# A pre-norm transformer block with a Walsh-Hadamard transform: a new order of output projection and butterflies, and more weight buffers

### What is the reference?

```python
def fwht(x):                        # along the last axis, n = 8192
    h = 1
    while h < n:
        xb = x.reshape(-1, n // (2 * h), 2, h)
        a = xb[:, :, 0, :]
        b = xb[:, :, 1, :]
        x = jnp.stack([a + b, a - b], axis=2).reshape(-1, n)
        h *= 2
    return x / sqrt(n)

x = query                                        # (4, 2048, 2048) float32
# causal attention, 16 heads of 128
y = layernorm(x)
q, k, v = y @ w_q + b_q, y @ w_k + b_k, y @ w_v + b_v
x = x + softmax(mask(q k^T / sqrt(128))) v @ w_o + b_o
# gated feed-forward, hidden size 8192
y = layernorm(x)
hidden = fwht(silu(y @ W1.T) * (y @ W3.T))
x = x + hidden @ W2.T
```

### What was edited?

The `wo` buffers are placed before attention, and their loads no longer wait for its end. The output projection runs the first half of the tokens through all 16 column blocks, then residual and spill of that half, then the second half; each column block of `wo` is loaded twice. Distance 32 of the butterfly is done block by block inside the loop from block 32 on; the pairs of distances 1 to 16 of blocks 0 to 31 go into a queue from which up to five are taken per block, in order, as long as the front pair's inputs are there; the rest follows the loop, then all of blocks 32 to 63. The buffers of `w2t` become four, and their loads wait for the end of the butterflies and of the loop rather than for the Hadamard matmuls.

```diff
+        ar.alloc("wo_s", NDC * 128 * 2 * 4)         
...
-        preset(["wo0", "wo1", "wo2", "wo3", "oT_w", "x1_w", "xres0", "xres1"])
-        ar.alloc("wo_s", NDC * 128 * 2 * 4, side="top")
+        preset(["oT_w", "x1_w", "xres0", "xres1"])
...
-        for doc in range(16):
-            buf = doc % 4
-            W_wo = emit("gpsimd", ...)
-            for j in range(2):
-                bank = (doc * 2 + j) % 2
+        for j in range(2):
+            for doc in range(16):
+                buf = (j * 16 + doc) % 4
+                W_wo = emit("gpsimd", ...)
+                bank = doc % 2
...
-        for tc in range(NQC):
-                w = [("S", S_oproj_done)] if doc == 0 and tc == 0 else []
+            for tc in range(j * 4, j * 4 + 4):
+                    w = [("S", S_need)] if doc == 0 else []
...
             if hb == 31:
-                emit_bfly(list(range(0, 32)), [1, 2, 4, 8, 16])
-        emit_bfly(list(range(32, 64)), [1, 2, 4, 8, 16])
-        V_h64_done = emit_bfly(list(range(0, 64)), [32])
+                bf_pending = bfly_pairs(0, 32, [1, 2, 4, 8, 16])
+            if hb >= 32:
+                emit_one_bfly(hb - 32, 32)
+                drained = 0
+                while (bf_pending and drained < 5 and
+                       bf_pending[0][0] + bf_pending[0][1] <= hb - 32):
+                    emit_one_bfly(*bf_pending.pop(0))
+                    drained += 1
+        while bf_pending:
+            emit_one_bfly(*bf_pending.pop(0))
+        for i, dd in bfly_pairs(32, 64, [1, 2, 4, 8, 16]):
+            emit_one_bfly(i, dd)
+        V_h64_done = cnt["V"]
...
+        preset(["colh0", "colh1", "colh2", "colh3"])
+        ar.alloc("colbuf", 4 * 32 * 128 * 2, side="top")
...
-        preset(["colh0", "colh1", "o2T", "outb0", "outb1"])
-        ar.alloc("colbuf", 2 * 32 * 128 * 2, side="top")
+        preset(["o2T", "outb0", "outb1"])
...
-                        waits=g_wait(f"colh{hbuf % 2}"), inc=f"Lch{hbuf % 2}", n=16)
+                        waits=g_wait(f"colh{hbuf}"), inc=f"Lch{hbuf}", n=16)
```

More of the change, by code:

```diff
@@ L299, in build_nc @@
         pt_guard = None
+        ar.alloc("wo_s", NDC * 128 * 2 * 4)
+        wo_all = aview("wo_s", BF16, NDC * 128 * 4)
+        wo_sv = [wo_all[:, i * NDC * 128:(i + 1) * NDC * 128] for i in range(4)]
         ar.alloc("attnT", NDC * TQ * 2)
@@ L528, in build_nc @@
         ar.free("xlnT"); ar.free("bvb"); ar.free("recip"); ar.free("rb")
-        preset(["wo0", "wo1", "wo2", "wo3", "oT_w", "x1_w", "xres0", "xres1"])
-        ar.alloc("wo_s", NDC * 128 * 2 * 4, side="top")
-        wo_all = aview("wo_s", BF16, NDC * 128 * 4)
-        wo_sv = [wo_all[:, i * NDC * 128:(i + 1) * NDC * 128] for i in range(4)]
+        preset(["oT_w", "x1_w", "xres0", "xres1"])
         ar.alloc("oT", NDC * TQ * 2, side="top")
@@ L536, in build_nc @@
         wo_src = wo_h.rearrange("(hc p) n -> p hc n", p=128)
-        for doc in range(16):
-            buf = doc % 4
[L540 to L544, removed]
-            for j in range(2):
-                bank = (doc * 2 + j) % 2
+        ar.alloc("x1", NQC * D * 4)
+        x1 = aview("x1", F32, NQC * D)
+        ar.alloc("xres0", D * 4, side="top"); ar.alloc("xres1", D * 4, side="top")
+        xres = [aview("xres0", F32, D), aview("xres1", F32, D)]
+        V_x1 = [None] * NQC
+        wo_src2 = wo_h.rearrange("(hc p) n -> p hc n", p=128)
+        S_oev = {}
+        for j in range(2):
+            for doc in range(16):
+                buf = (j * 16 + doc) % 4
+                W_wo = emit("gpsimd",
+                            lambda e, _b=buf, _doc=doc: e.dma_start(
+                                out=wo_sv[_b][:, :].rearrange("p (hc n) -> p hc n", hc=NDC),
+                                in_=wo_src2[:, :, _doc * 128:(_doc + 1) * 128]),
+                            waits=g_wait(f"wo{buf}"), inc=f"Wo{buf}", n=16)
+                bank = doc % 2
                 T_o = None
@@ new lines, in build_nc @@
+                S_oev[(j, doc)] = emit(
+                    "scalar",
+                    lambda e, _b=bank, _doc=doc, _j=j: e.activation(
+                        out=oT[:, _doc * TQ + _j * 512:_doc * TQ + (_j + 1) * 512],
+                        in_=pf(_b)[:, :], func=AF.Identity, bias=bo_s[:, _doc:_doc + 1]),
+                    waits=[("T", T_o)] + (g_wait("oT_w") if doc == 0 and j == 0 else []),
+                    inc="S")
+                g_set(f"pbank{bank}", "S", S_oev[(j, doc)])
@@ new lines, in build_nc @@
+            for tc in range(j * 4, j * 4 + 4):
+                L_xr = emit("sync",
+                            lambda e, _tc=tc: e.dma_start(
+                                out=xres[_tc % 2][:, :],
+                                in_=x_h[_tc * 128:(_tc + 1) * 128, :]),
+                            waits=g_wait(f"xres{tc % 2}"), inc=f"Lxe{tc % 2}", n=16)
+                T_tr = None
+                S_need = S_oev[(j, 15)]
+                for doc in range(16):
+                    bank = 6 + doc // 8
+                    slot = doc % 8
+                    w = [("S", S_need)] if doc == 0 else []
+                    if doc in (0, 8):
+                        w += g_wait(f"pbank{bank}")
+                    T_tr = emit("tensor",
+                                lambda e, _b=bank, _s=slot, _doc=doc, _tc=tc: e.transpose(
+                                    pbf(_b)[:, _s * 128:(_s + 1) * 128],
+                                    oT[:, _doc * TQ + _tc * 128:_doc * TQ + (_tc + 1) * 128],
+                                    identb[:, :]),
+                                waits=w, inc="T")
+                V_as = None
+                for dseg in range(4):
+                    bank = 6 + dseg // 2
+                    off = (dseg % 2) * 512
+                    V_as = emit("vector",
+                                lambda e, _b=bank, _o=off, _tc=tc, _d=dseg: e.tensor_tensor(
+                                    out=x1[:, _tc * D + _d * 512:_tc * D + (_d + 1) * 512],
+                                    in0=xres[_tc % 2][:, _d * 512:(_d + 1) * 512],
+                                    in1=pbf(_b)[:, _o:_o + 512], op=ALU.add),
+                                waits=[("T", T_tr), (f"Lxe{tc % 2}", L_xr)] +
+                                      (g_wait("x1_w") if tc == 0 and dseg == 0 else []),
+                                inc="V")
+                g_set("pbank6", "V", V_as)
+                g_set("pbank7", "V", V_as)
+                g_set(f"xres{tc % 2}", "V", V_as)
+                V_x1[tc] = V_as
+                emit("sync",
+                     lambda e, _tc=tc: e.dma_start(
+                         out=x1_hbm[_tc * 128:(_tc + 1) * 128, :],
+                         in_=x1[:, _tc * D:(_tc + 1) * D]),
+                     waits=[("V", V_as)], inc="SX", n=16)
@@ L616, in build_nc @@
         ST_x1 = cnt["SX"]
         ar.free("wo_s"); ar.free("oT"); ar.free("attnT")
+        ar.free("xres0"); ar.free("xres1")
         preset(["xsq0", "xsq1", "xln0", "xln1", "xln2T_w"])
@@ L654, in build_nc, with bfly_pairs, emit_one_bfly @@
         slot_last_v = {}
-        def emit_bfly(indices, dists):
+        def bfly_pairs(lo, hi, dists):
+            out = []
             for dd in dists:
-                for i0 in range(indices[0], indices[-1] + 1, 2 * dd):
+                for i0 in range(lo, hi, 2 * dd):
                     for i in range(i0, i0 + dd):
[L660 to L675, removed]
+                        out.append((i, dd))
+            return out
+        def emit_one_bfly(i, dd):
+            a_s, b_s = loc[i], loc[i + dd]
+            f_s = bf_state["spare"]
+            V1 = emit("vector",
+                      lambda e, _a=a_s, _b=b_s, _f=f_s: e.tensor_tensor(
+                          out=hslot(_f, 0, TQ), in0=hslot(_a, 0, TQ),
+                          in1=hslot(_b, 0, TQ), op=ALU.add),
+                      inc="V")
+            V2 = emit("vector",
+                      lambda e, _a=a_s, _b=b_s: e.tensor_tensor(
+                          out=hslot(_a, 0, TQ), in0=hslot(_a, 0, TQ),
+                          in1=hslot(_b, 0, TQ), op=ALU.subtract),
+                      inc="V")
+            slot_last_v[f_s] = V1
+            slot_last_v[a_s] = V2
+            loc[i], loc[i + dd], bf_state["spare"] = f_s, a_s, b_s
+        bf_pending = []
         for hb in range(NHB):
@@ L731, in build_nc @@
             if hb == 31:
-                emit_bfly(list(range(0, 32)), [1, 2, 4, 8, 16])
-        emit_bfly(list(range(32, 64)), [1, 2, 4, 8, 16])
-        V_h64_done = emit_bfly(list(range(0, 64)), [32])
+                bf_pending = bfly_pairs(0, 32, [1, 2, 4, 8, 16])
[11 more added lines that the diff above has]
+        V_h64_done = cnt["V"]
         ar.free("w1_s"); ar.free("w3_s"); ar.free("silu0"); ar.free("silu1")
         ar.free("xln2T")
+        preset(["colh0", "colh1", "colh2", "colh3"])
+        ar.alloc("colbuf", 4 * 32 * 128 * 2, side="top")
+        colb_all = aview("colbuf", BF16, 4 * 32 * 128)
```

(16 more changed lines are left out.)

### What does the profiler show before the change?

How to read it: one execution, slowest core, us unless ns; L and a number is a source line. 1 busy time by engine, 2 the same in 40 slices (tenths; PEclk the granted TensorE clock), 3 DMA queues, 4 the chain that set the end, 5 groups by cost and what they waited for, 6 DMA issues and landing times.

```text
span 3883.8 us, 33704 instructions; the slowest of 8 cores (3850.6 to 3883.8 us)
## 1 busy us (share of the span) xinstructions
PE 2679.9 (69%) x12416; PEld 1216.3 (31%) x12416; DVE 948.2 (24%) x1347; ACT 541.9 (14%) x660; POOL 299.9 (8%) x237
## 2 busy tenths in 40 slices
PE   0148678687876978841699993599970567756774
PEld 0124324142341424321244441244430123322332
DVE  4623141321413223015200007400038400000001
ACT  1113031222312223101000000000000600000000
POOL 0000000000000000100111110011100011111110
PEclk9998889798987989875799997799985688878987
DMA  3230202202022020741578884388840099999996
GB/s 125 80 51 1 33 6 28 33 1 33 1 33 33 1 33 1 85 122 54 52 68 76 77 77 42 33 76 76 76 44 0 4 107 95 101 125 122 95 100 119
DMA packets 619916, 225.08 MB, mean 58 GB/s; under 512 B 562288, under 2 KB 611440, under 8 KB 613616
## 3 DMA queue, kind: packets, MB, share of 16 engines
q0 software_dynamic: 610064, 168.31, 44.0%
q1 hardware_dynamic: 9696, 54.62, 4.1%
HBM read 374.43 MB, written 16.78 MB: 101 GB/s over the span
## 4 chain that ended last, share of the span: by engine, by line
PE 59%; DMA 18%; DVE 17%; issue 3%; ACT 2%; DVEq 1%; POOL 0%; SPq 0%; ACTq 0%; POOLq 0%
PE pfd L704 11%; PE pfd L697 11%; DMA arena<-w2t 10%; PE pfd L797 8%; PE pfd L341 6%; PE pfd L392 6%; DMA arena<-wk 4%; PE pfd L428 4%; PE pfd L436 3%; DVE arena L663 3%; DVE arena L668 3%; PE pfd L555 3%; PE pfd L368 3%; DVE arena L500 3%; PE pfd L451 3%
## 5 line engine op out<-in xcount | busy, mean ns | idle before, releaser
L704 PE MATMUL pfd<-arena 128*128 128x512 bf16 x2048 | 779.8, 381 | 111.1 <-DVE arena L721 102.0
L697 PE MATMUL pfd<-arena 128*128 128x512 bf16 x2048 | 779.7, 381 | 10.3 <-DMA arena<-w1t 10.3
L797 PE MATMUL pfd<-arena 128*128 128x512 bf16 x2048 | 512.9, 417 | 186.1 <-DMA arena<-w2t 186.1
L797 PEld LDWEIGHTS pfd<-arena 128*128 128x128 bf16 x2048 | 214.0, 106 | 484.5 <-issue 288.2
L341 PE MATMUL pfd<-arena 128*128 128x512 bf16 x1024 | 237.4, 397 | 156.7 <-DMA arena<-wk 156.7
L704 PEld LDWEIGHTS pfd<-arena 128*128 128x128 bf16 x2048 | 201.1, 98 | 357.7 <-issue 118.8
L721 DVE TENSOR_TENSOR arena<-arena,pfd 128x512 bf16<-128x512 bf16 x128 | 88.0, 687 | 796.7 <-ACT arena L713 796.3
L697 PEld LDWEIGHTS pfd<-arena 128*128 128x128 bf16 x2048 | 201.1, 98 | 253.2 <-issue 14.3
L461 ACT ACTIVATE arena<-pfd 128x1024 bf16<-128x1024 f32 x192 | 196.7, 1024 | 406.7 <-PE pfd L451 401.6
L255 PE MATMUL pfd<-arena 128*128 128x128 bf16 x384 | 44.8, 310 | 293.9 <-DVE arena L243 293.9
L392 PE MATMUL pfd<-arena 128*128 128x256 bf16 x2048 | 224.9, 273 | 0.0
(11 more groups left out here) (57 smaller groups left out, 1800.4 us busy)
## 6 DMA issues: line engine op xcount, KB each, us to landing
arena<-w2t POOLq DMA_DIRECT2D x64, 1024.0 KB, 11.4
arena<-w1t POOLq DMA_DIRECT2D x64, 512.0 KB, 7.5
arena<-w3t POOLq DMA_DIRECT2D x64, 512.0 KB, 9.5
arena<-x SPq DMA_DIRECT2D x24, 1024.0 KB, 5.9
arena<-wq POOLq DMA_DIRECT2D x8, 1024.0 KB, 12.2
arena<-wk POOLq DMA_DIRECT2D x8, 1024.0 KB, 16.3
arena<-wv POOLq DMA_DIRECT2D x8, 1024.0 KB, 20.5
arena<-wo POOLq DMA_DIRECT2D x16, 512.0 KB, 6.3
```

The lines of the kernel that those rows point to most:

```text
L697: lambda e, _b=gate_b, _dc=dc, _qb=qb, _buf=buf: e.matmul(pf(_b)[:, :], w1_sv[_buf][:, _dc * 128:(_dc + 1) * 128], xln2T3[:, _dc, _qb * 51 ...
L704: lambda e, _b=lin_b, _dc=dc, _qb=qb, _buf=buf: e.matmul(pf(_b)[:, :], w3_sv[_buf][:, _dc * 128:(_dc + 1) * 128], xln2T3[:, _dc, _qb * 512 ...
L797: lambda e, _b=bank, _hb=hb, _buf=hbuf, _s=slot, _qb=qb: e.matmul(pf(_b)[:, :], colh[_buf][:, (_hb % 32) * 128:((_hb % 32) + 1) * 128], hs ...
```

### How long did it take before?

| what | value |
|---|---|
| timed runs | 4111.4 and 3942.63 us (median 4027.02) |
| profiled execution | 3885.34 us |
| its span (slowest core, core 5) | 3883.8 us |
| spans of the 8 cores | 3850.6 to 3883.8 us |
| granted TensorE clock, share of full, by core | 0.849 to 0.859 |
| PE matmul busy | 2679.9 us (69%) |
| VectorE (DVE) busy | 948.2 us (24%) |
| ScalarE (ACT) busy | 541.9 us (14%) |
| chain that ended last | PE 59%, DMA 18%, DVE 17%, issue 3%, ACT 2% |

### What happened to the run time?

Run time went down by 5.6%.

The changed kernel takes 3676.0 us (median of 11 runs, 3661.38 to 3939.57), the kernel before 3927.12 us (median of 10, 3880.23 to 4164.89). The ratio is 0.944, 95% interval 0.9407 to 0.9473. The profiled execution took 3676.15 us, that of before 3885.34.

What follows compares the result with a forecast made beforehand. The prediction gave four touched stages each its own limit, with the down projection's DMA full. Its terms, -105 + 54 - 18 - 50 + 5 = -114 us, were about 3% of 3,885 us; it forecast 3,800 us, from 3,715 to 3,920.

Steps and rivals of the forecast that it cites:

- The middle stall, -105 us: Gate/up loop: spreading 160 VectorE butterfly operations over later blocks removes TensorE's 102.0 us idle before PSUM is released; -105 us.
- The tail, +54 us: Behind the gate/up loop: the queue blocks at its head, leaving 292 butterfly operations after the last product; +54 us.
- the Hadamard matmuls that now overlap it, -18 us: Behind the gate/up loop: first-half Hadamard matmuls overlap the tail, leaving some 16 blocks instead of 32 after it; -18 us.
- The output projection, +5 us: Output projection: doubled weight loads make each half DMA-bound at some 70 us, mostly paid by prefetch and residual overlap; +5 us.
- The down projection, -50 us: Down projection: four loads land before the stage and four rather than two across the middle pause; -25 us twice.
- Four buffers cannot speed up saturated transfers: Down projection: with DMA share 1.02 and 10.5 us a load, extra buffers gain only through loads made ahead; -50 us.
- The strongest way to the other side: Whole kernel: doubled loads cost 70 us, tail 54 us, buffers give nothing, only the middle stall is won; 3,905 us.

### Why the direction was right and the size was not

**Main cause.** The gain of 225 us in the mean span of the cores (209 us in the time of the profiled executions, which the slowest core sets) comes from two places, less what the tail behind the gate/up loop gives back. One is the butterflies' stall in the middle of the loop: -107 us, as forecast. The other is the down projection, -145 us, about three times what was forecast, because its DMA engines were not full before. With two weight buffers each was refilled only after its own 32 matmuls, and load and matmuls took turns: in two rounds of the kernel before the DMA was next to idle in 15 of 40 slices. With two buffers put back into the changed kernel the stage was at 716.5 us again (573.6 with four, 718.7 before) and the kernel at 3806.74 us.

**The middle stall, -105 us: right.** VectorE's 160 operations stood ahead of the products that free PSUM, and TensorE waited 102.0 us for them. The loop got 107.0 us shorter, and with the new order of the butterflies alone put into the kernel before, it got 108 us shorter (892 against 1,000 us on cores 4 to 7).

**The tail, +54 us, and the Hadamard matmuls that now overlap it, -18 us: right.** The queue is blocked at its head as was worked out from the code: 292 operations are left behind the loop, 232.5 us, instead of 224 in 178 us. With the butterflies alone the way from the loop to the down projection grew by 267 - 233 = 34 us on those cores; the terms gave 36.

**The output projection, +5 us: right, by terms that cancel.** The forecast had each half bound by its loads, at some 70 us. On the slowest core each took 65 us, of which TensorE waited some 6 us for `wo` (a load lands after 10.1 instead of 6.3 us) and was busy in the rest. The prefetch under attention saved 9.1 us, and the stage from the first matmul to the loop cost 9.4 more.

**The down projection, -50 us: wrong, and the step that failed is "Four buffers cannot speed up saturated transfers".** It rested on a DMA share of 1.02. That share sums up the time of packets, and packets overlap, those of one load too: with a single load on its way it was 1.81. A share of 1.0 over 40 slices of which 25 are active is 40 / 25 = 1.6 in the active ones, and the idle ones bring it back to 1.0. The 10.5 us a load was about half the time of a round (a load of about 12, 32 matmuls of 8.1 to 10.0, 0.6 us of issue, 21.5 us in all for two loads that overlap), and not the time that the engines need. Three runs say so. With half the matmuls left out and all loads kept, the stage fell from 719 to 651 us, which full engines don't allow. With the same SBUF cut into four buffers of half the size the old kernel took 3725.68 to 3730.47 us, 0.961 of its time, and the stage 564 us. With four buffers but late first loads the mean span of the changed kernel was 3644.7 us against 3643.8, so the loads ahead, which the forecast counted on, are the small part: 13 us in front of the stage, most of it lost again in the stage. In sum the forecast had 50 us here, and 145 + 13 = 158 came; these 108 us are the miss of about 111 in mean span (-225 instead of -114).

**The forecast time was also not the sum.** -114 us from 3,885 is 3,771 us, and the prediction says 3,800 without a reason for the 29 us between. The measured 3,676 us is 95 us under the sum.

On the slowest cores, by the rows of the matmul group, the stage and the first load in front of it got 148 us shorter: 186.1 - 74.8 = 111 us are waits for `w2t`, and 512.9 - 475.9 = 37 us are matmuls that run shorter. After a wait of 5 us the first 32 took 8.1 to 10.0 us, the next 32 7.1, and the granted clock of the first half of the stage was 0.84 of 2.4 GHz before and 0.94 after, with fewer waits. That the second part follows from the first was argued from the rows and not shown: the run with extra matmuls in the gaps, meant to price the clock alone, made the loads longer and the mean span 46 us longer.

The Trainium skill has two sentences that would have helped. "Perfetto Trace Analysis", section "Identifying the Most-Contended Engine", tells one to judge the DMA by the bandwidth used rather than by occupancy, as 16 engines make occupancy misleading; the trace agrees, 1.02 of share at 100 GB/s with idle slices, 1.37 at 123. The same page of the Trainium skill, "Optimization Strategy", says that consistent bubbles "can mean there isn't enough SBUF/PSUM for the next tile to be allocated (buffer count, tile sizes)"; the wait of about 5 us in each column block was such a bubble, and four buffers took most of it away, with twice the SBUF and with the same SBUF in smaller tiles (186.1 us of waits before, 74.8 and 79.4 then).

**The strongest way to the other side** had the doubled weight loads at 70 us and no gain from buffers. The first cost about 9 us, less the prefetch's 9, and the buffers gave the largest single gain.

### What carries over to other kernels?

A share of DMA time near 1 doesn't say that the engines are full: look at the bytes in slices of a microsecond over one round, and at the chain; if it alternates between one load and the matmuls that use it, the round of the buffer is a suspect. Here more buffers helped, and so did the same bytes cut into more and smaller buffers, at no SBUF. A queue of ready work that is taken strictly in order can leave most of that work behind: here 20 of 80 pairs were taken inside the loop, and what was left made the way behind it 34 us longer.

### What did the runs show of the hardware that was not expected?

- The rate of a core's casting loads (float32 to bf16, 256 bytes a packet) reached 183 GB/s in single slices while the engines were idle in between. Where all cores load all the time, the first half of the changed kernel's down projection had 121 to 136 GB/s on the eight cores (123 on the slowest). What sets the lower figure was not tried.
- The packet time of a single load came to 1.81 times the time of the 16 engines, at 180 GB/s.
- With 16 matmuls that nothing reads added behind each column block, loads of 1,024 KB took 14.2 instead of 11.4 us to land, though DMA work and buffers were the same. The cause is open.
- Four buffers of 512 KB moved as much as four of 1,024 KB (126 and 123 GB/s), at 11.8 and 25.1 us to landing.
